# Chain halves ahead of the scores in the layer 1 attention pairs

### Which function is being tuned?

```python
def _L1_attn_ref(encodings, attn_W, attn_b, out_W, out_b):
    B, N, D, H = (1, 4096, 1024, 16)
    HS = D // H
    NEG_INF = -10000.0
    b, n, d = encodings.shape
    qkv = encodings @ attn_W + attn_b
    qkv = qkv.reshape(b, n, H, 3 * HS).transpose(0, 2, 1, 3)
    q, k, v = jnp.split(qkv, 3, axis=-1)
    scores = jnp.einsum('bhki,bhqi->bhkq', k, q) / math.sqrt(HS)
    mask = jnp.arange(n)[:, None] <= jnp.arange(n)[None, :]
    scores = jnp.where(mask, scores, jnp.float32(NEG_INF))
    prob = jax.nn.softmax(scores, axis=2)
    combined = jnp.einsum('bhkq,bhkl->bhql', prob, v)
    out = combined.transpose(0, 2, 1, 3).reshape(b, n, d)
    return out @ out_W + out_b
...
x = _layernorm(x + _L1_attn_ref(x, ...), axis=-1)
```

### Which lines change?

In a pair that has chain halves beside it, TensorE issues the halves first and the scores of the next two steps after them. On ScalarE the eviction of a chain that ends at step m comes after the exponential of step m + 1, where it came after that of step m + 2. Pairs without halves are as they were.

```diff
@@ -590,13 +590,13 @@
             scores(1)
             for n in range(0, LAST + 1, 2):
                 beside = PLACE.get(n, []) + PLACE.get(n + 1, [])
+                for i, half in beside:
+                    flow(i, half)
                 if n + 2 <= LAST:
                     scores(n + 2)
                 if beside:
                     if n + 3 <= LAST:
                         scores(n + 3)
-                    for i, half in beside:
-                        flow(i, half)
                     values(n)
                     values(n + 1)
                     sums(n)
@@ -807,10 +807,10 @@
                     e.wait_ge(mm.at("attn", "v", n - 4))
                 h.activation(prob(n)[:, :, q0:512], PSW[n % 2][:, :].rearrange("p (h c) -> p h c", c=512)[:, :, q0:512],
                              AF.Exp).then_inc(*ac.inc("attn", "p", n))
-                for i, half in PLACE.get(n - 2, ()):
+                for i, half in PLACE.get(n - 1, ()):
                     if half and FLOW[i][0] != "o":
                         evicted(i)
-            for n in (LAST - 1, LAST):
+            for n in (LAST,):
                 for i, half in PLACE.get(n, ()):
                     if half and FLOW[i][0] != "o":
                         evicted(i)
```

### Where does the old version spend its time?

One profiled execution on the slowest core, in us unless ns is written; L12 is line 12 of the kernel. 1 busy time (PEld: TensorE's weight loads), 2 busy tenths in 40 slices (PEclk: granted clock), 3 DMA queues, 4 the chain that ended last, 5 costly groups with the idle time before them and its releaser, 6 DMA issues.

```text
span 2160.7 us, 29892 instructions; the slowest of 8 cores (2141.7 to 2160.7 us)
## 1 busy us (share of the span) xinstructions
PE 1950.6 (90%) x10052; PEld 834.4 (39%) x10052; DVE 1358.8 (63%) x2291; ACT 816.3 (38%) x1151; POOL 433.2 (20%) x584
## 2 busy tenths in 40 slices
PE   4989898989999998979999999999989988988997
PEld 1333344444444444434444444443333332223443
DVE  2668755655564736388888888833643535666785
ACT  1563333571433324012122112225666667662111
POOL 5221233205241514200000000022212113220000
PEclk9999899999999999989999999999999999999999
DMA  9994469838575579772122222385000107103211
GB/s 142 166 168 91 87 135 187 150 72 245 136 223 161 182 189 198 192 127 41 34 47 56 42 44 57 64 129 93 1 1 11 50 1 133 35 29 75 83 49 69
DMA packets 286709, 215.62 MB, mean 100 GB/s; under 512 B 224992, under 2 KB 229344, under 8 KB 286048
## 3 DMA queue, kind: packets, MB, share of 16 engines
q1 hardware_dynamic: 245120, 110.93, 24.6%
q0 software_dynamic: 41440, 102.80, 23.3%
HBM read 177.50 MB, written 41.42 MB: 101 GB/s over the span
## 4 chain that ended last, share of the span: by engine, by line
PE 57%; DVE 19%; issue 7%; ACT 7%; DMA 6%; POOL 2%; SPq 1%; DVEq 1%; ACTq 0%; POOLq 0%
PE ps L350 30%; PE ps L467 9%; ACT BIG L808 4%; DVE BST L893 3%; PE ps L534 3%; PE ps L560 3%; PE ps L531 2%; PE ps L537 2%; PE ps L528 2%; PE ps L578 2%; DVE QSC L1090 2%; DVE QG L1082 2%; PE ps L585 1%; DMA ROT<-w_gate 1%; SPq L1474 1%
## 5 line engine op out<-in xcount | busy, mean ns | idle before, releaser
L350 PE MATMUL ps<-BIG 128*128 128x512 f16 x4608 | 1032.3, 384 | 110.5 <-DMA BIG<-Wq 28.1
L350 PEld LDWEIGHTS ps<-BIG 128*128 128x128 f16 x4608 | 449.6, 99 | 672.2 <-issue 190.3
L808 ACT ACTIVATE BIG<-ps 128x1024 f16<-128x1024 f32 (+1 forms) x320 | 269.4, 901 | 104.3 <-PE ps L560 104.1
L467 PE MATMUL ps<-BIG 128*128 128x512 f16 x1024 | 224.4, 381 | 8.1 <-ACT BIG L753 4.0
L350 PE MATMUL ps<-BIG,KVN 128*128 128x512 f16 (+1 forms) x768 | 159.9, 367 | 22.5 <-DVE bct L1140 21.3
L1420 POOL TENSOR_TENSOR BIG<-BIG,consts_b_s 128x256 f16<-128x256 f16 x128 | 87.7, 700 | 370.2 <-ACT BIG L808 369.6
L467 PEld LDWEIGHTS ps<-BIG 128*128 128x128 f16 x1024 | 100.0, 98 | 130.7 <-issue 13.8
L753 ACT ACTIVATE BIG<-ps,consts_f_s 128x512 f16<-128x512 f32 x128 | 86.5, 684 | 143.0 <-PE ps L350 142.6
L560 PE MATMUL ps<-BIG 64*128 64x512 f16 (+3 forms) x640 | 103.7, 351 | 33.0 <-ACT BIG L808 32.5
L1307 POOL TENSOR_TENSOR bct<-bct,QG 128x1024 f16<-128x1024 f16 (+1 forms) x57 | 106.7, 1872 | 97.9 <-DVE bct L878 97.5
L350 PEld LDWEIGHTS ps<-BIG,KVN 128*128 128x128 f16 x768 | 74.8, 99 | 108.1 <-issue 35.6
(11 more groups left out here) (206 smaller groups left out, 2364.8 us busy)
## 6 DMA issues: line engine op xcount, KB each, us to landing
BIG<-w2scr SPq DMA_DIRECT2D x128, 256.0 KB, 5.4
wgoA<-bct POOLq DMA_DIRECT2D x33, 256.0 KB, 5.0
w2scr<-W POOLq DMA_DIRECT2D x32, 256.0 KB, 7.3
BIG<-W POOLq DMA_DIRECT2D x32, 256.0 KB, 19.3
y<-BIG SPq DMA_DIRECT2D x16, 512.0 KB, 2.6
XST<-w_gate POOLq DMA_DIRECT2D x12, 512.0 KB, 9.9
BIG<-xT POOLq DMA_DIRECT2D x32, 128.0 KB, 23.4
ROT<-w_gate POOLq DMA_DIRECT2D x8, 512.0 KB, 11.8
```

What stands on the lines that cost most here:

```text
L350: last = h.matmul(bank, lhs[j], rhs[j][b], start=(j == 0), stop=(j == n - 1 and extra is None))
L467: last = h.matmul(DB[j][half], blk(G3, k2, 512, j * 128, j * 128 + 128), blk(WAB, k2 % 8, 1024, half * 512, half * 512 + 512), start=(k2 = ...
L808: h.activation(prob(n)[:, :, q0:512], PSW[n % 2][:, :].rearrange("p (h c) -> p h c", c=512)[:, :, q0:512], AF.Exp).then_inc(*ac.inc("attn" ...
```

### How long did it take before?

| | |
|---|---|
| time, median of 3 runs (lowest to highest) | 2163.55 us (2159.23 to 2165.82) |
| profiled execution, its own time | 2162.28 us |
| its span, slowest core (fastest core) | 2160.7 us (2141.7 us) |
| TensorE busy over the span | 1950.6 us (90%) |
| ScalarE, VectorE, GpSimd busy | 816.3 us, 1358.8 us, 433.2 us |
| chain of waits, share by engine | PE 57%, DVE 19%, issue 7%, ACT 7%, DMA 6% |
| attention of layer 1, first to last scores | 1474.0 to 1938.2 us |
| TensorE busy in 1550 to 1600 us, in 1850 to 1900 us | 44.00 of 50 us, 45.10 of 50 us |
| granted TensorE clock in both | 1.00 |

### Faster or slower?

New time over old: 0.989, so faster.

| | before | after |
|---|---|---|
| time, median | 2162.3 us | 2139.7 us |
| ratio, 95% interval | | 0.989 [0.986, 0.992] |
| profiled execution, its own time | 2162.28 us | 2142.45 us |
| its span, slowest core (fastest core) | 2160.7 us (2141.7 us) | 2140.9 us (2103.1 us) |
| attention, first scores to last sums | 466.2 us | 435.4 us |

The kernel became 22.6 us faster. One of the four executions after, at 2328.31 us, was disturbed; it is in the median, but not in the ratio, and the median of the other three is 2137.0 us. Here is the head of the page after, and its groups for the values and the scores (busy, mean ns | idle before, its releaser).

A forecast was written before the change was run, and what follows sets the result against it. TensorE was taken to set the pace, its largest wait 29.4 us of scores for exponentials. Gains of 12, 4 and 3 us sum to 19, less 2 for new waits: 2163.5 - 17 = 2146.5 us, range 2137 to 2158.

The forecast's parts named there:

- The start of a unit is where it differs: At a unit's start, three halves (2.76 us) put first cover the scores' 1.07 us wait; steady equal pairs change nothing.
- qc 1, 12 us forecast: In the 8 units of qc 1, the start wait and a second 0.43 us wait go: 8 x 1.5 = 12 us.
- qc 2, 3 us forecast: In the units of qc 2, a gain of 3 us, less in units that then wait for VectorE instead.
- the halves are even: At qc 2 the chain halves were taken as even, with 3 us counted for the block.
- 3.8 us of waits for VectorE: TensorE's waits for VectorE, 3.8 us, were to stay as they were.
- qc 3, 4 us forecast: At qc 3 the 0.67 us wait goes, but exponentials then run back to back: 0.5 us a unit, 4 us.
- qc 0, nothing forecast: In the units of qc 0, nothing is gained.
- 2 us for new waits: Of the 19 us summed gain, 2 us given back for small new waits.
- GpSimd's waits: Waits for GpSimd, 6.4 us, were to stay; values come at the same distance from their exponentials as before.
- The rival that was feared: Exponentials begun behind halves delay scores and values 1.5 us in 24 units, 36 us: 2180 us; slower by over 0.3%, chance 0.05.

### Why was the prediction right in direction, and which steps missed?

A unit below is one block of 512 queries (qc, 0 to 3) with one pair of heads; there are eight at each qc. TensorE works through a unit in pairs of steps, and a chain half is four projection matmuls that stand beside such a pair.

**The main cause.** The change made the attention of layer 1 30.8 us shorter (466.2 to 435.4 us), because the chain halves now stand between a unit's short diagonal values and the next scores, and cover the exponentials that those scores wait for. The waits of the scores for ScalarE fell from 32.5 us (29.4 and, in the first pair, 3.1) to none. New waits for GpSimd's masks took 5.4 us back (6.7 to 12.1), and the waits for VectorE fell by 1.8 us; that is 28.9 us. TensorE's busy time in the stage fell by 3.1 us (422.8 to 419.7), 1.7 of it because the clock no longer falls in the first unit (below), the rest not broken down, and gaps under 0.15 us grew by 1.2 us in all. That makes the 30.8 us. The whole gain needs both parts of the change: with the TensorE order alone the stage took 447.8 us, with the evictions moved alone 526.5 us.

**"The start of a unit is where it differs": right, but half the story.** The forecast held that in a steady run of equal pairs nothing changes, and that the halves of the first pair cover the wait at the start. They do. But with the change in the first pair of each unit alone the stage gave 8.4 us only, because the wait moved to the second pair, whose own halves still stood behind the scores. The gain needs the same order in every pair.

**The evictions.** The forecast gave them no term of their own. They are worth 12.4 us once the halves stand ahead, and cost 60.3 us without that.

**qc 1, 12 us forecast: 9.4 measured.** Seven units each gave 1.3 to 1.4 us, close to the 1.5 read from the rows; the first unit had no wait at its start and gave 0.1.

**qc 2, 3 us forecast: 11.1 measured. This is the term that was mis-sized most.** The forecast judged this block by "the halves are even". They are not at its start, which has three, and each of the last three units of the block has three waits, as the timeline of TensorE before the change shows for one:

```profile
1730.63 0.39 PE L560 MATMUL ps<-BIG 64*128 64x512 f16 x2 [1.07 <-ACT BIG L808]
...
1738.05 0.39 PE L560 MATMUL ps<-BIG 64*128 64x512 f16 x2 [0.54 <-ACT BIG L808]
...
1743.48 0.23 PE L560 MATMUL ps<-BIG 64*128 64x128 f16 x2 [0.43 <-ACT BIG L808]
```

The second ends on exponentials queued behind an eviction. The last three units gave 1.9 us each, those next to the waits for VectorE about 0.9. Split by block, the waits of the scores in the trace before are 10.5 us at qc 1, 9.8 at qc 2 and 9.2 at qc 3: qc 2 had nearly as much to give as qc 1, where the forecast counted 12 us against 3. The 3.8 us of waits for VectorE, which it held fixed, lie in this block too and fell to 2.0.

**qc 3, 4 us forecast: 5.4 measured,** about 0.6 us a unit against 0.5. As forecast, the eight exponentials behind the start run back to back at 0.93 us a step, before and after. This reading held.

**qc 0, nothing forecast: 4.8 us measured,** all in its first unit, 12.9 to 8.0 us; units 1 to 7 are unchanged at 7.5. Before the change ScalarE came to the first exponential late:

```profile
1474.12 0.60 ACT L795 ACTIVATE BIG<-ps 128x512 f16<-128x512 f32 x1 [1.13 <-PE ps L534]
1474.74 1.28 ACT L808 ACT_TABLE_LOAD   x1
1476.03 2.22 ACT L808 ACTIVATE BIG<-ps 128x1024 f16<-128x1024 f32 x3
```
```profile
1477.20 0.29 PE L560 MATMUL ps<-BIG 64*128 64x256 f16 x2 [2.69 <-ACT BIG L808]
1477.90 0.23 PE L560 MATMUL ps<-BIG 64*128 64x128 f16 x2 [0.42 <-ACT BIG L808]
1478.07 5.31 PE L528 MATMUL ps<-BIG 128*128 128x512 f16 x16
```

An eviction and a table load stood in front of it, and the scores waited 2.69 and 0.42 us. Then the 16 matmuls of four halves took 5.31 us instead of the 3.63 that the same 16 took after the change, 1.7 us more, as the granted clock was 0.60 of full speed there. The three together are the 4.8 us. The table load of 1.28 us is still there after the change, but under the halves. The Trainium skill, "ScalarE: Activation LUTs", section "What ACT_TABLE_LOAD costs", gives about 1283 ns for a load; the trace agrees. The same section of the Trainium skill adds about 1380 ns of drain to every switch; here the load begins 0.02 us after the eviction ends and the exponential 0.01 us after the load, so this trace has no such time.

**2 us for new waits: too little.** The masks alone cost 5.4 us: TensorE, no longer held up by its scores, comes to the values before a mask is ready, by about 0.24 us once a unit at qc 1 and, at qc 3, in three places of a unit (0.53, 0.29, 0.25 us) where there had been two (0.49, 0.22). The forecast had GpSimd's waits stay, as the values would keep their distance from their exponentials. The rival that was feared, that exponentials begun behind the halves would hold up scores and values by some 1.5 us at each start, did not come: no scores wait for ScalarE at all.

**From the stage to the time.** The forecast was 17 us, from 2163.5 to 2146.5 us; the median fell by 22.6 us, inside the range of 2137 to 2158 but near its lower end, while the stage fell by 30.8. In the profiled executions the slowest core began the attention at 1484.4 us, where before it had been at 1474.0: 10.4 us went into parts that the change doesn't touch. The eight cores began it between 1456.4 and 1474.0 us before and between 1449.4 and 1484.4 us after, 1465.2 and 1462.8 us in the mean, so this is a spread among the cores and not a cost of the change. The mean of the eight spans did fall by the whole gain of the stage, from 2151.7 to 2117.6 us; but the slowest core, which makes the time, stood 9 us above that mean before and 23 us after. What makes the start vary stays open. That the total came near was luck, two errors that met: the terms missed 13.8 us of the stage's gain, and part of that gain didn't reach the time of the slowest core.

### What carries over to other kernels?

Where independent work is put between dependent groups, count how much of it stands in each interval between two groups that wait. The largest portion belongs into the interval that has least of its own, here the one behind the short diagonal products. Whoever moves it has to move what consumes it on the other engine's queue as well, and in every iteration: each part alone brought a fraction of the gain, or a loss of up to 60 us. And where the shape of a loop changes, sum the waits of each stretch by itself; a price read in one block said little of the next.

### What was not expected of the hardware?

A wait can cost more than its length. At the waits of 2.69 and 0.3 to 0.4 us in the first unit of the attention the granted TensorE clock fell to its lower level, 1.2 GHz of 2.4, on all eight cores of the kernel before. The window over the halves on the slowest core reads 0.60. Its row has start and end, length, the busy times of TensorE's matmuls and weight loads, VectorE, ScalarE and GpSimd, and then the granted clock:

```profile
1477.90:1481.40 3.50, 3.50 (x11) 1.32 (x12) 0.00 (x0) 0.45 (x2) 1.28 (x2) 0.60 1.04 205
```

After the change the same halves run at 1.00 and 23 matmuls stand in a like window instead of 11:

```profile
1488.30:1491.70 3.40, 3.36 (x23) 1.30 (x24) 0.00 (x0) 1.90 (x4) 2.00 (x3) 1.00 0.99 188
```

It also fell behind two lesser waits of 0.66 and 0.99 us close together, with the change in all pairs but the first: 16 matmuls took 5.31 us there as well. But the same waits do not always bring it. Of the seven units of qc 0 with this pair of waits on the slowest core of that kernel, three lost about 1.7 us more (11.0 us instead of 9.4). And in its first unit the wait of 2.69 us stands as before, while the 16 matmuls behind it kept the full clock (1.00):

```profile
1481.20 0.28 PE L560 MATMUL ps<-BIG 64*128 64x256 f16 x2 [2.69 <-ACT BIG L813]
...
1482.06 3.63 PE L528 MATMUL ps<-BIG 128*128 128x512 f16 x16
```

What decides between the two was not tested. Part of the loss in the two slower kernels is clock, not waiting: TensorE's busy time in the stage is 443.4 us with the evictions moved alone and 431.8 us with the change in all pairs but the first, against 422.8 us before, for the same matmuls.
